# A decoder layer on eight cores: projection bias as two TensorE products, scale passes in odd rows, the last sequence's h in two parts, and a new order of work

### Which function is being tuned?

```python
x = x + attn(layernorm(x))          # ... y @ W_proj + b_proj
x = x + xattn(layernorm(x), ctx, ctx, mask)
x = x + ffn(layernorm(x))           # x: (64, 128, 256)

def fp4_quant_dequant(x):           # blocks of 16 along the last dimension
    scale = max(max(abs(xb)) / 6.0, 1e-12)
    xn = xb / scale
    q = GRID[searchsorted(MID, abs(xn))] * sign(xn) * scale
def fp4_linear(x, w):
    return einsum("bsk,nk->bsn", fp4_quant_dequant(x), fp4_quant_dequant(w))
def ffn(x):                          # w_gate, w_up: (704, 256); w_down: (256, 704)
    h = silu(fp4_linear(x, w_gate)) * fp4_linear(x, w_up)
    return fp4_linear(h, w_down)
```

### What does the change do?

1. The projection bias: ScalarE and DVE split it into two fp16 parts (`bp16`), and TensorE adds each by one product with the identity at the start of every projection of stage A. The eight adds of GpSimd are gone.
2. The pass of `to_units` that makes the scales is given its row as a two-dimensional view with an odd number of rows (for x with two columns more).
3. The last sequence's h is handled in two parts, columns 0 to 527 and 528 to 703. Its units have their sign turned, two passes fold the limit into the rounding, and the part for the limit is gone. The last transposes and the last down product are in two parts too.
4. The first rounding pass of GATE and the first two of TAILS go from GpSimd to DVE, the third of TAILS from DVE to GpSimd.
5. The loads are issued in another order, and so are the lists of all engines and the banks of USES. (These lists are long; the diff shows parts of them.)

```diff
--- before.py
+++ after.py
 ROUND = 2.0 ** 22 + 8
+ODD_ROWS = {33: 3, 16: 9, 44: 11, 80: 5, 88: 11}
+HCUT = FF // NCH * (NCH - 1)
+LAST_H = (("hq", 7, slice(0, HCUT), slice(0, HCUT // BLK), NCH - 1), ("hz", 0, slice(HCUT, FF), slice(HCUT // BLK, FF // BLK), NCH))
...
-        bp = sb("bp", [P, D])
+        bp16 = sb("bp16", [P, 2, D], F16)
...
-        xamax = sb("xamax", [P, D // BLK])
-        xscale = sb("xscale", [P, D // BLK])
+        xamax = sb("xamax", [P, D // BLK + 2])
+        xscale = sb("xscale", [P, D // BLK + 2])
         xinv = sb("xinv", [P, D // BLK])
...
+        hscale_last = sb("hscale_last", [P, FF // BLK])
...
+            sp.dma_start(xt[:, 0, :], x[0]).then_inc(sem("x0_in"), 16)
+            load_weight(1)
             sp.dma_start(ident[:, :], c_ident).then_inc(sem("ident_in"), 16)
-            sp.dma_start(xt[:, 0, :], x[0]).then_inc(sem("x0_in"), 16)
             for r in BIAS_ROWS:
                 sp.dma_start(table_sb[r:r + BUCKETS, :], table).then_inc(sem("table_in"), 16)
                 sp.dma_start(bucket_sb[r:r + BUCKETS, :], c_bucket).then_inc(sem("table_in"), 16)
-            load_weight(1)
             load_weight(0)
+            sp.dma_start(xt[:, 1, :], x[1]).then_inc(sem("x1_in"), 16)
             for dst, src in ((parity, c_parity), (bprow, bp_a)):
                 sp.dma_start(dst[:], src).then_inc(sem("consts_in"), 16)
             sp.wait_ge(sem("bqk_clear"), 1)
@@ -315,22 +320,21 @@
                 sp.dma_start(bqk_raw[r:r + 1, :], bqk_a.rearrange("(o n) -> o n", o=1)).then_inc(sem("consts_in"), 16)
             sp.dma_start(bvc[:, :], bv_a.rearrange("(c p) -> p c", p=P), allow_slow_non_contiguous=True)\
                 .then_inc(sem("consts_in"), 16)
-            sp.dma_start(xt[:, 1, :], x[1]).then_inc(sem("x1_in"), 16)
+            sp.dma_start(ctxt[:, 0, :], ctx[0]).then_inc(sem("ctx0_in"), 16)
             load_weight(2)
+            sp.dma_start(rowf[:, :, :], c_row).then_inc(sem("row_in"), 16)
             load_batch(GATE, w_gate)
             load_weight(3)
-            sp.dma_start(maskt[:, :, :], mask.rearrange("b p s -> p b s")).then_inc(sem("mask_in"), 16)
-            sp.dma_start(rowf[:, :, :], c_row).then_inc(sem("row_in"), 16)
-            sp.dma_start(ctxt[:, 0, :], ctx[0]).then_inc(sem("ctx0_in"), 16)
+            load_weight(4)
             sp.dma_start(xt[:, 2:N, :], x[2:N].rearrange("b p d -> p b d")).then_inc(sem("x_in"), 16)
-            load_weight(5)
-            load_batch(UP, w_up)
             for a, src in enumerate((w_gate, w_up)):
                 sp.dma_start(mlp[TAILS][:, a * D:(a + 1) * D], src[FULL * P:FF]).then_inc(sem(f"mlp_in{TAILS}"), 16)
-            load_weight(4)
+            load_batch(UP, w_up)
+            load_weight(5)
             sp.dma_start(ctxt[:, 1:N, :], ctx[1:N].rearrange("b p d -> p b d")).then_inc(sem("ctx_in"), 16)
             sp.dma_start(mlp[DOWN][:, :].rearrange("p (m f) -> p m f", m=KT),
                          w_down.rearrange("(m p) f -> p m f", p=P)).then_inc(sem(f"mlp_in{DOWN}"), 16)
+            sp.dma_start(maskt[:, :, :], mask.rearrange("b p s -> p b s")).then_inc(sem("mask_in"), 16)
             for t in range(SKEW["E"], STEPS):
                 sp.wait_ge(sem(f"work{work_of(t, ('E', 'down'))}_free"), work_used(t, ("E", "down")) + 1)
...
-            def add_projection_bias(b):
-
-                pool.wait_ge(sem("L_xn"), b + 1)
-                pool.wait_ge(sem("bp_ready"), 1)
-                nc.gpsimd.tensor_tensor(xt[:, b, :], xt[:, b, :], bp[:, :], ALU.add).then_inc(sem("L_xbias"), 1)
-
...
-            round_batch(GATE, 0)
             round_batch(GATE, 1)
             round_batch(GATE, 2)
+            weight_remainder(4)
             rsqrt_L(2)
             remainder_A0(1)
-            L_add_bias(0)
             remainder_A1(1)
-            L_add_bias(1)
             remainder_A2(1)
             remainder_A3(1)
-            weight_remainder(4)
             round_batch(UP, 0)
             round_batch(UP, 1)
             round_batch(UP, 2)
-            round_batch(TAILS, 0)
-            L_add_bias(2)
             rsqrt_L(3)
-            round_batch(TAILS, 1)
             weight_remainder(5)
-            L_add_bias(3)
             remainder_A0(2)
+            rsqrt_A(1)
             remainder_A1(2)
-            rsqrt_A(1)
             remainder_A2(2)
             remainder_A3(2)
+            round_batch(TAILS, 2)
             rsqrt_L(4)
             round_batch(DOWN, 1)
             round_batch(DOWN, 2)
...
-            def E_hT0(t):
-                take(t, ("E", "hT0"), hqT[:, 0, 0:4, :])
+            def aha_once(t):
+                magnitude("hq", N - 1, hh[(N - 1) % 2][:, 0:HCUT], hc[:, 0:HCUT])
+
+            def ahb_once(t):
+                magnitude("hz", 0, hh[(N - 1) % 2][:, HCUT:FF], hc[:, HCUT:FF])
...
+            def bp_once():
+                act.wait_ge(sem("bp_up"), 1)
+                nc.scalar.activation(bp16[:, 0, :], gu[:, 0:D], ACT.Copy).then_inc(sem("bp_hi"), 1)
+
+            normalise_L(0)
...
-            def to_units(name, n, v, amax, scale, inv, factor):
+            def to_units(name, n, v, amax, scale, inv, factor, sign=1.0):
                 rows, width = v.shape
                 blocks = width // BLK
                 nc.vector.tensor_reduce(amax[0:rows, 0:blocks], by_block(v, width), AX_X, ALU.max,
                                         apply_absolute_value=True).then_inc(sem(f"{name}_amax"), 1)
                 dve.wait_ge(sem(f"{name}_amax"), n + 1)
-                nc.vector.tensor_scalar(scale[0:rows, 0:blocks], amax[0:rows, 0:blocks], 1.0 / 6.0, factor * TINY,
-                                        ALU.mult, ALU.max).then_inc(sem(f"{name}_scale"), 1)
+                if name == "xq" and n == 0:
+                    dve.wait_ge(sem("xamax_clear"), 1)
+                odd = ODD_ROWS.get(blocks, 1)
+                cols = blocks + 2 if blocks == D // BLK else blocks
+                nc.vector.tensor_scalar(scale[0:rows, 0:cols], amax[0:rows, 0:cols].rearrange("p (a n) -> p a n", a=odd),
+                                        1.0 / 6.0, factor * TINY, ALU.mult, ALU.max).then_inc(sem(f"{name}_scale"), 1)
                 dve.wait_ge(sem(f"{name}_scale"), n + 1)
                 nc.vector.reciprocal(inv[0:rows, 0:blocks], scale[0:rows, 0:blocks]).then_inc(sem(f"{name}_inv"), 1)
                 dve.wait_ge(sem(f"{name}_inv"), n + 1)
-                nc.vector.scalar_tensor_tensor(by_block(v, width), by_block(v, width), 1.0 - 2.0 ** -23,
+                nc.vector.scalar_tensor_tensor(by_block(v, width), by_block(v, width), sign * (1.0 - 2.0 ** -23),
                                                spread(inv, rows, width), ALU.mult, ALU.mult).then_inc(sem(f"{name}_y"), 1)
+
+            def round_negated(name, n, v, c):
+
+                dve.wait_ge(sem(f"{name}_abs"), n + 1)
+                nc.vector.scalar_tensor_tensor(v, c, ROUND, v, ALU.max, ALU.add).then_inc(sem(f"{name}_up"), 1)
+                dve.wait_ge(sem(f"{name}_up"), n + 1)
+                nc.vector.scalar_tensor_tensor(v, c, ROUND, v, ALU.max, ALU.subtract).then_inc(sem(f"{name}_round"), 1)
...
-            def round_last_h():
-
-                b = N - 1
-                dve.wait_ge(sem("hq_c"), N)
-                nc.vector.tensor_tensor(hh[b % 2], hh[b % 2], hc, ALU.add).then_inc(sem("hq_up"), 1)
-                dve.wait_ge(sem("hq_up"), N)
-                nc.vector.tensor_tensor(hh[b % 2], hh[b % 2], hc, ALU.subtract).then_inc(sem("hq_round"), 1)
-                dve.wait_ge(sem("hq_round"), N)
-                nc.vector.tensor_tensor(by_block(hq, FF), by_block(hh[b % 2], FF), spread(hscale, P, FF), ALU.mult)\
-                    .then_inc(sem("hq_done"), 1)
+            def last_h_to_units(part):
+
+                name, n, cols, blocks, chunks = LAST_H[part]
+                dve.wait_ge(sem("gu_free"), NCH * (N - 1) + chunks)
+                to_units(name, n, hh[(N - 1) % 2][:, cols], hamax[:, blocks], hscale_last[:, blocks], hinv[:, blocks], 2.0, -1.0)
+
+            def round_last_h(part):
+
+                name, n, cols, blocks, _ = LAST_H[part]
+                round_negated(name, n, hh[(N - 1) % 2][:, cols], hc[:, cols])
+                width = cols.stop - cols.start
+                dve.wait_ge(sem(f"{name}_round"), n + 1)
+                nc.vector.tensor_tensor(by_block(hq[:, cols], width), by_block(hh[(N - 1) % 2][:, cols], width),
+                                        spread(hscale_last[:, blocks], P, width), ALU.mult).then_inc(sem(f"{name}_done"), 1)
             def store_output(t):
                 b = t - SKEW["E"]
...
             def A_residual(t):
-                dve.wait_ge(sem("L_xbias"), t)
                 add_to_residual(t, ("A", "proj"), x1[:, (t - 1) % 4, :], xt[:, t - 1, :])
...
+                nc.vector.memset(xamax[:, D // BLK:D // BLK + 2], 0.0).then_inc(sem("xamax_clear"), 1)
...
-                dve.wait_ge(sem("bp_up"), 1)
```

(208 more changed lines are left out.)

490 lines of the change are left out of this document (242 added, 248 removed), and 24 rows, old and new, of the table USES.

### What did one profiled run look like?

One profiled execution on the slowest core, in us unless ns is written; L12 is line 12 of the kernel. 1 busy time (PEld: TensorE's weight loads), 2 busy tenths in 40 slices (PEclk: granted clock), 3 DMA queues, 4 the chain that ended last, 5 costly groups with the idle time before them and its releaser, 6 DMA issues.

```text
span 314.8 us, 7847 instructions; the slowest of 8 cores (311.5 to 314.8 us)
## 1 busy us (share of the span) xinstructions
PE 256.0 (81%) x3114; PEld 172.0 (55%) x3114; DVE 240.8 (76%) x516; ACT 164.4 (52%) x366; POOL 197.1 (63%) x239
## 2 busy tenths in 40 slices
PE   1867867867989899998899999887997987786644
PEld 1533434454567577666656676565765664464333
DVE  2789999857459858977986899498778768659582
ACT  3983832652765575757446673665364553531321
POOL 5559999986733755859377573935766283683600
PEclk9985785778999799999979999999897899689969
DMA  4998000000000000000000000000000000000000
GB/s 104 235 311 267 11 2 1 2 0 2 2 0 2 2 3 2 3 0 3 2 17 2 3 3 19 0 2 2 19 2 1 2 17 3 1 19 0 17 2 33
DMA packets 8634, 8.80 MB, mean 28 GB/s; under 512 B 979, under 2 KB 7700, under 8 KB 8598
## 3 DMA queue, kind: packets, MB, share of 16 engines
q1 hardware_dynamic: 8598, 8.30, 9.1%
HBM read 7.25 MB, written 1.05 MB: 26 GB/s over the span
## 4 chain that ended last, share of the span: by engine, by line
PE 38%; POOL 20%; DVE 17%; issue 9%; SPq 6%; ACT 6%; DMA 2%; POOLq 1%; DVEq 0%; ACTq 0%
POOL probs_lo L430 9%; PE gu L1888 5%; PE work L1792 5%; PE work L1801 4%; PE scoreT L1854 3%; PE pv L1869 3%; PE work L1905 3%; PE work L1780 2%; PE score L1814 2%; DMA raw_v_B<-wv_b 2%; PE score L1823 2%; SPq L298 2%; PE scoreT L1847 2%; DVE negmax_A L1233 2%; DVE negmax_B L1233 2%
## 5 line engine op out<-in xcount | busy, mean ns | idle before, releaser
L430 POOL TENSOR_TENSOR probs_lo<-probs,probs_hi 128x512 f16<-128x512 f32 x64 | 76.8, 1212 | 49.9 <-ACT probs L734 47.9
L731 ACT ACTIVATE probs_hi<-scoreT 128x512 f16<-128x512 f32 x64 | 38.3, 598 | 28.0 <-PE scoreT L1854 27.8
L734 ACT ACTIVATE probs<-scoreT 128x512 f32<-128x512 f32 x64 | 38.5, 602 | 0.1
L1888 PE MATMUL gu<-wgu,xqT 128*128 128x352 f16 x180 | 32.7, 319 | 3.6 <-DVE mlp L1227 2.2
L1905 PE MATMUL work<-wd,hqT 128*128 128x256 f16 (+1 forms) x144 | 21.2, 304 | 5.9 <-DVE hqT L1198 5.5
L1888 PEld LDWEIGHTS gu<-wgu,xqT 128*128 128x128 f16 x180 | 16.4, 99 | 13.6 <-DVE mlp L1227 4.4
L1233 DVE TENSOR_REDUCE negmax_A<-score 128x4 bf16<-128x512 f32 x32 | 21.0, 683 | 2.9 <-PE score L1823 2.7
L1233 DVE TENSOR_REDUCE negmax_B<-score 128x4 bf16<-128x512 f32 x32 | 20.7, 683 | 2.6 <-PE score L1823 2.4
L1905 PEld LDWEIGHTS work<-wd,hqT 128*128 128x128 f16 (+1 forms) x144 | 14.5, 108 | 11.7 <-DVE hqT L1198 6.0
L724 ACT ACTIVATE th<-gu 128x176 f32<-128x176 f32 x30 | 9.6, 319 | 18.3 <-PE gu L1888 18.2
L1224 DVE SCALAR_TENSOR_TENSOR th<-th,gu 128x176 f32<-128x176 f32 x30 | 10.0, 332 | 8.9 <-ACT th L724 8.3
(11 more groups left out here) (231 smaller groups left out, 743.8 us busy)
## 6 DMA issues: line engine op xcount, KB each, us to landing
out<-outt SPq DMA_DIRECT2D x8, 128.0 KB, 1.7
ctxt<-ctx SPq DMA_DIRECT2D x1, 896.0 KB, 10.5
xt<-x SPq DMA_DIRECT2D x1, 768.0 KB, 10.5
mlp<-w_down SPq DMA_DIRECT2D x1, 704.0 KB, 11.7
mlp<-w_gate SPq DMA_DIRECT2D x1, 640.0 KB, 8.1
mlp<-w_up SPq DMA_DIRECT2D x1, 640.0 KB, 9.0
raw_qk_A<-wqk_a SPq DMA_DIRECT2D x1, 512.0 KB, 5.4
raw_qk_B<-wqk_b SPq DMA_DIRECT2D x1, 512.0 KB, 9.8
```

Of the source, the lines that this page charges most:

```text
L430: nc.gpsimd.tensor_tensor(probs_lo[:, u % 4, :], probs[:, u % 2, :], probs_hi[:, u % 4, :], ALU.subtract).then_inc(sem("probs_lo"), 1)
L731: nc.scalar.activation(probs_hi[:, u % 4, :], scoreT[u % 2][:, :], ACT.Exp).then_inc(sem("probs_hi"), 1)
L734: nc.scalar.activation(probs[:, u % 2, :], scoreT[u % 2][:, :], ACT.Exp).then_inc(sem("probs"), 1)
L1888: last = nc.tensor.matmul(bank[:, 0:2 * CW].rearrange("p (a f) -> p a f", a=2), xqT[:, sx, k, :], wgu[:, wx, k, :, c * CW:(c + 1) * CW], s ...
```

### How fast was the old version?

| | |
|---|---|
| time, median of 3 runs | 319.86 us (316.98 to 320.73) |
| the profiled execution: time | 316.73 us |
| its span on the slowest core | 314.8 us (cores: 311.5 to 314.8) |
| granted TensorE clock, mean of each core | 0.886 to 0.918 |
| busy: PE / PEld / DVE / ACT / POOL | 81% / 55% / 76% / 52% / 63% |
| chain that ended last | PE 38%, POOL 20%, DVE 17%, issue 9%, SP queue 6%, ACT 6% |
| DMA | 8.80 MB, nearly all of it in the first 31 us |

### What was expected?

Bounds: DVE and GpSimd full until about 65 us, PE from 80 us, a serial chain in the last 15 us. 319.86 - 4 + 1 - 4 = 312.9 us, perhaps 1.5 us less for stalls: 311.5 us, range 305.5 to 317.5.

### Did it help?

New time over old: 0.962, so faster.

The new kernel takes 306.27 us (median of 4 runs, 304.5 to 307.87); the kernel before took 318.42 us on the same chips (4 runs, 316.8 to 320.73). The ratio is 0.962, with a 95% interval of 0.9552 to 0.9687: 12.2 us less. The prediction of 311.5 us was on the right side, and the time lies in its range, near the low end. Every ratio is to the kernel before as it ran beside the kernel in question on the same chip (317 to 320 us), and leaves out slow executions, such as those in which one die ran at a lower clock.

A forecast was written before the change was run, and what follows sets the result against it.

The forecast's parts named there:

- Front: Until about 65 us: near 9 us of passes leave GpSimd; DVE being as full, 4 us counted as won.
- The reading that DVE was as full as GpSimd: Until about 65 us: both busy 18.8 to 19.8 of each 20 us, so only 4 of 9 us counted.
- DVE no longer stands 2.38 us in the scale pass of GATE: Front: DVE's scale pass over 80 columns would no longer take 2.38 us.
- The reading that it stood there because GpSimd held something: Front: the author's own explanation of DVE's 2.38 us in the scale pass over 80 columns.
- Bias products: Middle: TensorE gets 16 products of 128x256 at 0.12 us each, adding 2 us.
- Middle: From 80 us, PE busy 37.2 of 40 us: new list order gains 0 to 3 us, counted as 1.
- The way to the other side: New order makes TensorE wait for banks, clock stays low longer in the front, eating gains: 321 us.
- End: Last 15 us: h's first 528 columns ahead of remainders, limit pass gone, less work behind the last pass: 4 us less.
- the 1.5 us counted for that: End: only 6 of 18 products behind the last pass over h, 1.5 us saved.
- the 1.5 us counted for shorter stalls elsewhere: Outside the summed terms: shorter stalls of GpSimd beside DVE give perhaps 1.5 us, from 312.9 to 311.5 us.

### Why was the prediction right in its side and range, and wrong in where the time comes from?

**The main cause.** The new kernel is 12.2 us faster (318.42 to 306.27 us), and the larger part is the new order of the engines' work. With the bias as products, the scale passes in odd rows and the last h in two parts, but the old lists, loads and banks, the kernel took 313.07 us (ratio 0.9838 against 0.962, which is 6.9 of the 12.2 us), and its last output came 8.9 us later than the new kernel's (307.2 against 298.3 us, medians over the cores). That kernel also had the weights' rounding passes on their old engines; this can bear on the first 1.4 us of the 8.9, those up to 93 us. Most of the 8.9 us (6.8) lies in two steps of the pipeline, between 190 and 250 us. There, in the old order, GpSimd's remainders of the probabilities ran beside DVE's passes that quantise x. Five of these DVE passes ended only behind GpSimd's (among them 1.24 us instead of 0.41, and 1.12 instead of 0.29), which put off the next remainder that DVE makes, and the PSUM bank that it frees. TensorE waited 1.35 us and 2.15 us for such banks, and its granted clock, 1.00 before the waits, was 0.69 and 0.50 in the windows of 4 us behind them.

This was shown by cutting five of GpSimd's 64 remainder passes to 16 columns, in the kernel with the old order. When the five were those beside the quantisation of x, the waits went, the clock stayed at 1.00 on all cores between 208 and 252 us, and the kernel fell from 313.07 to 309.68 us (6.4 us earlier at the last output of the profiled execution). When they were five others of the same steps, it took 313.09 us, on the same chip as the 309.68 us, with the waits and the low clock in place. The new order gets nearly the same without leaving anything out: in step 8 GpSimd's list has one remainder between the square root and the first rounding pass of x, where there were four, and GpSimd waits for DVE instead. One pass is still held up in each of the two steps (0.56 and 0.88 us), where there were two and three. The new kernel's clock is 1.00 on all cores in the same stretch, and TensorE stood idle 3.3 to 3.7 us between 190 and 240 us, where it stood 6.2 to 6.7 us before. That the five cut passes act in the new kernel by the same amount was not run; the 2.5 us that are left at the last output between the cut kernel and the new one belong to the order as a whole, 0.9 us of them ahead of the first addition of self-attention.

**Front: 9 us of work off GpSimd, counted as 4 us.** It gave 1.9 us by 93 us. The reading that DVE was as full as GpSimd was right: in 20:40 and 40:60 us GpSimd fell from 18.8 and 19.8 us of 20 to 13.4 and 13.9, DVE stayed at 18.9 and 18.2. So most of what was taken off GpSimd bought nothing, and 4 us was still too much to count.

**DVE no longer stands 2.38 us in the scale pass of GATE.** The reading that it stood there because GpSimd held something fits the traces: the pass ended 0.06 us behind a pass of GpSimd when it took 2.38 us (kernel before), 1.52 us (the old kernel with odd rows alone, core 0) and 0.32 us (new kernel). It did get short, but not by the odd rows. With them alone in the old kernel the longest pass was still 2.38 us on most cores (ratio 0.994, 0.9893 to 0.9987), and without them in the new kernel the time was 306.48 us, the same as with them. The traces record the pass with the flat pattern [80,1,1] either way, so the odd rows never reached the instruction. The new lists moved the pass to where GpSimd's had 0.27 us left. The Trainium skill (SBUF — State Buffer, section SBUF: two separate sides) says that a GpSimd instruction and a VectorE instruction that uses both read ports (in a two-port mode, or with two SBUF inputs) take the port pair they share as an exclusive lock, for the whole instruction. The traces agree in this: the five DVE passes that were held up in steps 7 and 8 of the kernel before end 0.03 to 0.28 us behind a pass of GpSimd's, and the reduction that ran beside one took 0.42 us as it does alone.

**Bias products, counted as 2 us more.** They cost nothing that can be seen. With this alone the old kernel's ratio was 0.9983 (0.9948 to 1.0018), and its last output in the profiled execution came 1.4 us earlier. Their duration was added to the sum as if TensorE were full. It had waits that could take them in, and GpSimd's eight adds were gone; how much each of the two gave was not measured apart.

**Middle, counted as 1 us won by the order.** This is the term that was mis-sized: 8.1 us were won between the cross-attention of the first and of the last sequence. The prediction saw TensorE busy 37.2 of 40 us in one early window and concluded that little could be won behind it. It did not take in 216:224 and 236:248 us, where TensorE first stands idle (busy 2.48 and 1.85 us of 4) and then is fully busy at a clock of 0.69 and 0.50. The way to the other side that it named, an order that makes TensorE wait and lowers the clock, was the right mechanism with the sign turned round: the old order did this.

**End, with the last h in two parts, counted as 4 us.** It gave 2.8 us. h's first part does begin ahead of the remainders. But DVE makes the fp16 remainder of the first four tiles only behind its last pass over h, and so all 18 products still follow it, not 6 (2.23 us for 18 at 301.18 us); the 1.5 us counted for that did not come. From DVE's last pass over h to the end of the last addition it took 5.98 us before (306.65 to 312.63 us) and 3.44 us after (300.43 to 303.87 us), each on the slowest core, since only two of six transposes are left behind it and the first tiles' remainder runs beside them.

The terms missed in both directions. The front and the end came out 3.3 us lower than counted, bias and middle together 9.1 us better; the 1.5 us counted for shorter stalls elsewhere are part of the middle. That leaves 4.3 us by the marks, and the range was wide enough for them. That the time came out in the range is in part luck: the largest term was put near nothing, and two others were put too high.

### What carries over to other kernels?

When TensorE looks full, list its granted clock in short windows: a window with full busy time and a clock of 0.5 is worth a look, and here the wait ahead of it led to the cause. Where DVE and GpSimd both work on SBUF, look for DVE passes that take much longer than the shortest of the same shape, and see whether they end just behind a GpSimd pass; with GpSimd busy 60% of the span, moving its passes behind a short chain of DVE that TensorE waits for cost nothing that shows here. Check in the trace that a change of view has reached the instruction before building on it. To tell "less work" from "work elsewhere", cut the same amount in both places.

### What was not expected of the hardware?

A wait of TensorE of 2.15 us was followed by more than 4 us at the low clock (0.50 in 240:244, which is 1.2 of 2.4 GHz, and 0.70 in 244:248), and one of 1.35 us by 0.69 in 220:224. The waits cost about as much behind them as in themselves, or more: with both gone, TensorE's idle time between 190 and 240 us fell by 3.0 us, and the kernel was 6.7 us ahead at the self-attention of sequence 7, so some 3.7 us are an estimate of what the clock gave back. The Trainium skill (TensorE: Matmul & The Clock Gate, What's actually happening) says that the array's clock passes at half or at full rate by how busy the engine has been; the traces agree, with 1.00 ahead of the waits and 0.50 behind the longer one.

A DVE pass whose source was viewed as 5 rows of 16 was held up by GpSimd as the flat one was (1.52 us, and 2.38 us on most cores), and the trace records it as flat, [80,1,1]. The Trainium skill (VectorE: DVE Perf Modes, What auto-detection actually checks) ties the mode that uses both read ports for one source to the outermost dimensions of source and destination being both even or equal. The traces agree as far as they go: with 80 on both sides the pass was held up. What an odd dimension would have done no run here shows, since none was issued.
